# Turning energy, head, row and quantised tiles by DMA instead of on TensorE in a decoder layer

## The diff under test

The high and low halves are now made before the turn, in SBUF: ScalarE writes the high half, GpSimd the low half, into new buffers (`ohl`, `rhl`, `ehl`), and one transposing DMA from SyncE's queue turns both halves. The quantised tile is turned by one DMA straight from `xq` to `xqT`. The turns need no PSUM bank. The row steps are spread by two fp32 transposes of a broadcast column, without the diagonal matrix. All five order lists and the bank assignment are new.

```diff
 # SyncE
+            def turn(dst, t, src, signal):
+                sp.dma_start_transpose(dst[:, :, :, t * P:(t + 1) * P].rearrange("p h c m -> p (h c) m"),
+                                       src.rearrange("p h n -> p (h n)")).then_inc(signal.sem, 16)
+            def turn_heads(s, t):
+                wait(sp, to_lo, s, t + 1)
+                wait(sp, o1_sum, s, 0)
+                wait(sp, e_exp, s // 2, T)
+                turn(oT, t, ohl[:, t, :, :], to_in[t])
+            def turn_rows(s, t):        # tx_lo, x2_sum, cq_lo; x1T <- rhl
...
+            def turn_energies(b, t):    # ta_lo, x2_sum; aT <- ehl
...
+            def turn_quantised(s, t):
+                wait(sp, xq_out, s, t + 1)
+                wait(sp, hp_32, s, 0)
+                wait_for(sp, bo_out, 1)
+                sp.dma_start_transpose(xqT[:, :, t * P:(t + 1) * P], xq[:, t, :]).then_inc(xqT_out[t].sem, 16)
 # TensorE
-            def flip_energies(b, t): ...
-            def flip_heads(s, t): ...
-            def flip_rows(s, t): ...
-            def flip_quantised(s, t): ...
             def project_out(s, t):
-                wait(pe, to_lo, s, t + 1)
+                wait(pe, to_in[t], s, 16)
             def cross(s, t):
-                wait(pe, ta_lo, s // 2, T)
-                wait(pe, tx_lo, s, t + 1)
+                for arrived in ta_in:
+                    wait(pe, arrived, s // 2, T // 2 * 16)
+                wait(pe, tx_in[t], s, 16)
             def spread_steps(s):
-                wait(pe, dg_out, s, 2)
+                wait(pe, a_norm, s, 2)
                 ps = open_bank(("ib", s))
-                for h in range(2):
-                    ins = pe.matmul(ps[:, 0:HALF], ones[:], dg[:, :, h, :], start=h == 0, stop=h == 1)
+                for t in range(2):
+                    tile = 2 * (s % 2) + t
+                    ins = pe.transpose(ps[:, t * P:(t + 1) * P], amax[:, 3, tile:tile + 1].to_broadcast([P, P]), ident[:])
 # ScalarE
             def flip_heads(s, t):
-                wait(act, o1_sum, s, 0)
-                wait(act, e_exp, s // 2, T)
-                flipped(("to", s, t), oT, to_hi)
+                wait(act, o_out, s, NG)
+                wait(act, to_in[t], s, 0)
+                split(ohl[:, t, 0, :].rearrange("p (g d) -> p g d", g=NG), o[:, s % 2, :, t, :], to_hi.sem)
...
 # VectorE, in quantise: dg[:, t, 0, :] and dg[:, t, 1, :] are no longer written; xq is written ahead of the step
-                "ta": lambda b, t: flipped(("ta", b, t), aT, ta_hi, ta_lo),
-                "to": lambda s, t: flipped(("to", s, t), oT, to_hi, to_lo),
-                "tx": lambda s, t: flipped(("tx", s, t), x1T, tx_hi, tx_lo),
 # GpSimd
+            def heads_low(s, t):
+                wait(pool, to_hi, s, t + 1)
+                low(ohl[:, t, 1, :].rearrange("p (g d) -> p g d", g=NG), o[:, s % 2, :, t, :],
+                    ohl[:, t, 0, :].rearrange("p (g d) -> p g d", g=NG), to_lo.sem)
+            def rows_low(s, t):         # rhl from rows
...
+            def energies_low(b, t):     # ehl from e32
...
```

More of the change, by code:

```diff
@@ L35 @@
 VW = 2 * DH + 1
-CONSTS, ALL_CONSTS = 10, 12
+CONSTS, ALL_CONSTS = 8, 10
 DOWN_PARTS = 4
@@ L196 @@
[L196 to L197 removed]
+qp qk0.0.0@0 qk0.0.1@1 qk0.0.3@3 va0.0.0@0 qk0.0.2@2 cp0.1@1 cp0.0@4 va0.0.1@2 bv@0 en0.2@2 en0.1@1 mx0.0.0.2@0
+mx0.0.0.0@4 mx0.0.0.1@3 mx0.0.1.0@5 mx0.0.1.1@6 en0.0@7 qk0.1.0@4 mx0.0.1.2@0 qk0.1.1@7 nm0.0.0@0 mx0.0.3.1@6
+mx0.0.2.1@5 qk0.1.2@3 mx0.0.3.2@0 mx0.0.2.2@7 mx0.0.2.0@1 va0.1.0@4 mx0.0.3.0@2 qk0.1.3@5 st0.0.0.1@4 st0.0.0.0@6
@@ new lines @@
+va0.1.1@2 nm0.0.1@6 st0.0.1.1@3 st0.0.1.0@0 mx0.1.0.1@5 st0.0.0.2@4 mx0.1.0.2@7 mx0.1.0.0@1 mx0.1.0.4@4 mx0.1.0.6@6
+mx0.1.1.7@2 mx0.1.0.3@0 mx0.1.1.0@1 mx0.1.1.5@3 mx0.1.0.7@5 mx0.1.0.5@7 mx0.1.1.4@0 mx0.1.1.1@4 pv0.0.0.0@7
+pv0.0.0.1@7 pv0.0.0.2@7 pv0.0.0.3@7 st0.0.1.2@6 mx0.1.1.3@5 mx0.1.1.2@1 mx0.1.1.6@4 qk1.0.0@6 st0.0.3.0@0 st0.0.2.1@5
+st0.0.3.2@3 st0.0.2.2@1 st0.0.2.0@7 st0.0.3.1@4 pv0.0.1.0@2 pv0.0.1.1@2 pv0.0.1.2@2 nm0.1.0@7 pv0.0.1.3@2 qk1.0.1@6
+mx0.1.3.5@2 mx0.1.2.4@1 mx0.1.2.2@7 mx0.1.2.3@0 mx0.1.2.1@5 mx0.1.2.0@4 st0.1.0.2@4 st0.1.0.4@3 st0.1.0.1@6
@@ new lines @@
+mx0.1.2.6@5 pv0.0.2.0@7 pv0.0.2.1@7 pv0.0.2.2@7 pv0.0.2.3@7 mx0.1.2.5@0 mx0.1.3.7@1 st0.1.0.0@4 mx0.1.3.0@0
+mx0.1.2.7@5 st0.1.0.3@4 pv0.0.3.0@6 pv0.0.3.1@6 st0.1.0.6@7 mx0.1.3.1@3 st0.1.1.0@5 pv0.0.3.2@6 pv0.0.3.3@6
+mx0.1.3.3@0 mx0.1.3.2@3 st0.1.1.1@4 st0.1.0.5@5 mx0.1.3.6@6 mx0.1.3.4@4 pv0.1.0.0@3 st0.1.1.2@0 pv0.1.0.1@3
+st0.1.1.3@4 st0.1.1.5@2 st0.1.1.6@6 nm0.1.1@1 pv0.1.0.2@3 st0.1.1.4@5 pv0.1.0.3@3 qk1.0.2@0 st0.1.3.1@4 st0.1.2.6@5
+st0.1.2.0@1 st0.1.2.4@2 st0.1.2.1@7 st0.1.3.0@6 st0.1.2.2@1 en0.3@0 qk1.0.3@7 pv0.1.1.0@0 mx1.0.0.0@1 mx1.0.1.0@3
@@ new lines @@
+mx1.1.0.1@5 qk1.1.2@1 mx1.1.0.3@6 mx1.1.0.2@5 uu0.0.3@7 cp1.0@3 cp1.1@6 uu0.0.2@2 gg0.0.4@3 mx1.1.0.6@1 st1.0.0.1@5
+uu0.0.5@0 mx1.1.0.5@5 dn0.0.0.0@2 st1.0.0.2@5 nm1.0.1@6 mx1.1.0.7@7 en1.0@1 gg0.0.5@5 mx1.1.1.0@6 qk1.1.3@7
+pv1.0.0.0@6 pv1.0.0.1@6 pv1.0.0.2@6 pv1.0.0.3@6 gg0.0.6@4 st1.0.1.1@5 mx1.1.1.4@1 en1.1@3 st1.0.1.0@0 dn0.0.0.1@2
+ib1@5 mx1.1.1.1@0 dn0.0.0.2@2 mx1.1.1.2@4 st1.0.1.2@3 uu0.0.6@0 gg0.0.7@6 dn0.0.1.0@4 mx1.1.1.6@0 mx1.1.1.3@5
+mx1.1.1.5@7 mx1.1.1.7@3 dn0.0.1.1@4 pv1.0.1.0@5 pv1.0.1.1@5 pv1.0.1.2@5 pv1.0.1.3@5 st1.0.2.0@7 uu0.0.7@1 nm1.1.0@3
@@ new lines @@
+st1.0.2.2@7 dn0.0.1.2@4 mx1.1.2.6@3 st1.0.3.0@1 en1.2@5 mx1.1.2.0@0 mx1.1.2.1@6 dn0.0.0.3@2 mx1.1.2.3@5 mx1.1.2.2@0
+st1.0.2.1@6 dn0.0.1.3@4 en1.3@6 gg0.1.2@7 mx1.1.2.4@4 mx1.1.2.5@1 st1.0.3.1@5 uu0.1.0@0 mx1.1.2.7@5 gg0.1.1@2
+mx1.1.3.2@6 gg0.1.0@4 mx1.1.3.0@3 va1.1.0@1 pv1.0.2.0@3 pv1.0.2.1@3 pv1.0.2.2@3 pv1.0.2.3@3 gg0.1.5@4 st1.0.3.2@2
+uu0.1.1@0 st1.1.0.2@1 mx1.1.3.1@2 gg0.1.4@3 st1.1.0.5@0 uu0.1.3@5 gg0.1.3@6 uu0.1.2@1 va1.1.1@2 st1.1.1.2@1
+pv1.0.3.0@7 pv1.0.3.1@7 pv1.0.3.2@7 pv1.0.3.3@7 dn0.1.0.0@5 mx1.1.3.4@2 mx1.1.3.3@6 dn0.1.0.1@5 st1.1.0.0@6 uu0.1.4@2
@@ new lines @@
+st1.1.3.5@0 st1.1.3.4@3 st1.1.3.2@2 st1.1.2.6@1 qk2.0.3@5 pv1.1.2.3@6 pv1.1.3.0@2 st1.1.3.3@1 xm1.0.0@3 mx2.0.1.0@1
+mx2.0.0.0@5 pv1.1.3.1@2 va2.0.1@0 mx2.0.0.2@7 mx2.0.0.1@3 mx2.0.1.1@5 pv1.1.3.2@2 pv1.1.3.3@2 mx2.0.1.2@3 va2.0.0@6
+xm1.0.1@2 mx2.0.2.2@3 mx2.0.3.2@6 mx2.0.2.0@5 mx2.0.2.1@1 nm2.0.0@0 mx2.0.3.1@7 mx2.0.3.0@4 op1.1.0@2 op1.1.1@1
+qk2.1.0@0 nm2.0.1@6 qk2.1.1@1 st2.0.0.2@0 st2.0.0.1@7 st2.0.1.0@4 st2.0.0.0@2 qk2.1.2@3 qk2.1.3@4 mx2.1.0.1@6
+st2.0.1.1@3 mx2.1.1.0@0 xm1.1.0@1 mx2.1.0.0@4 xm1.1.1@3 mx2.1.0.3@4 mx2.1.0.7@1 mx2.1.0.2@6 gg1.0.0@7 st2.0.1.2@3
@@ new lines @@
+mx2.1.0.4@2 uu1.0.0@5 mx2.1.0.5@6 ib2@3 uu1.0.2@4 st2.0.2.0@3 mx2.1.0.6@2 gg1.0.1@6 cp2.0@3 cp2.1@1 st2.0.2.1@7
+gg1.0.2@0 st2.0.3.0@5 uu1.0.1@2 mx2.1.1.2@7 st2.0.2.2@3 mx2.1.1.1@6 en2.0@1 gg1.0.3@2 gg1.0.5@3 dn1.0.1.0@5
+mx2.1.1.6@1 mx2.1.1.3@0 mx2.1.1.5@7 gg1.0.4@6 mx2.1.1.4@4 mx2.1.1.7@0 uu1.0.3@2 dn1.0.0.0@4 en2.1@1 st2.0.3.1@2
+en2.2@7 nm2.1.0@0 dn1.0.1.1@5 mx2.1.2.0@1 uu1.0.5@0 mx2.1.2.2@2 pv2.0.0.0@1 pv2.0.0.1@1 dn1.0.0.1@4 uu1.0.4@6
+gg1.0.7@3 mx2.1.2.1@7 pv2.0.0.2@1 pv2.0.0.3@1 pv2.0.1.0@6 pv2.0.1.1@6 mx2.1.2.4@0 pv2.0.1.2@6 pv2.0.1.3@6 gg1.0.6@7
@@ new lines @@
+en2.3@2 uu1.0.6@1 dn1.0.0.2@4 mx2.1.2.3@6 uu1.0.7@7 mx2.1.2.5@3 dn1.0.1.2@5 mx2.1.3.0@6 st2.1.0.5@7 st2.0.3.2@0
+dn1.0.0.3@4 dn1.0.1.3@5 st2.1.0.0@4 pv2.0.2.0@2 mx2.1.3.1@0 ib3@3 mx2.1.3.2@1 pv2.0.2.1@2 st2.1.0.1@4 mx2.1.2.6@5
+st2.1.0.2@3 pv2.0.2.2@2 pv2.0.2.3@2 va2.1.0@4 mx2.1.2.7@3 pv2.0.3.0@2 pv2.0.3.1@2 st2.1.0.4@5 pv2.0.3.2@2 pv2.0.3.3@2
+gg1.1.2@3 st2.1.1.3@6 gg1.1.0@0 st2.1.0.3@2 va2.1.1@5 gg1.1.3@4 st2.1.1.2@0 st2.1.0.6@2 gg1.1.1@1 uu1.1.0@7
+pv2.1.0.0@5 pv2.1.0.1@5 pv2.1.0.2@5 pv2.1.0.3@5 mx2.1.3.3@7 uu1.1.2@0 st2.1.1.1@1 uu1.1.1@7 st2.1.1.0@2 op2.0.0@6
@@ new lines @@
+st2.1.1.4@1 mx2.1.3.5@7 mx2.1.3.6@2 uu1.1.3@5 gg1.1.4@6 uu1.1.5@3 pv2.1.1.0@1 gg1.1.5@0 mx2.1.3.4@4 pv2.1.1.1@1
+op2.0.1@5 st2.1.1.5@2 dn1.1.1.0@7 mx2.1.3.7@5 uu1.1.4@4 st2.1.1.6@2 dn1.1.0.0@6 gg1.1.6@3 nm2.1.1@2 uu1.1.6@5
+pv2.1.1.2@1 xm2.0.1@4 st2.1.2.2@5 st2.1.2.4@3 st2.1.3.1@2 st2.1.2.0@0 pv2.1.1.3@1 dn1.1.0.1@6 st2.1.2.3@5 st2.1.2.1@1
+dn1.1.0.2@6 st2.1.3.2@1 st2.1.2.5@5 st2.1.3.0@0 xm2.0.0@3 pv2.1.2.0@2 st2.1.2.6@0 st2.1.3.3@5 pv2.1.2.1@2 qk3.0.1@3
+pv2.1.2.2@2 pv2.1.2.3@2 pv2.1.3.0@1 gg1.1.7@0 qk3.0.0@4 dn1.1.1.1@7 pv2.1.3.1@1 dn1.1.1.2@7 st2.1.3.4@3 uu1.1.7@4
@@ new lines @@
+st2.1.3.6@3 qk3.0.2@2 ib4@4 dn1.1.0.3@6 st2.1.3.5@4 qk3.0.3@2 mx3.0.1.1@4 mx3.0.0.1@6 gg2.0.0@0 gg2.0.5@3 mx3.0.0.0@2
+uu2.0.0@5 pv2.1.3.2@1 mx3.0.0.2@2 pv2.1.3.3@1 uu2.0.4@0 gg2.0.1@6 uu2.0.1@5 mx3.0.1.0@2 dn1.1.1.3@7 uu2.0.2@2
+gg2.0.3@4 gg2.0.2@6 gg2.0.4@7 va3.0.0@5 uu2.0.6@1 uu2.0.3@6 va3.0.1@2 mx3.0.1.2@6 op2.1.1@5 gg2.0.6@0 nm3.0.0@6
+op2.1.0@7 mx3.0.2.0@6 uu2.0.5@2 qk3.1.0@7 st3.0.1.2@5 st3.0.0.2@0 st3.0.1.0@2 st3.0.0.1@3 st3.0.0.0@4 uu2.0.7@1
+gg2.0.7@6 xm2.1.0@3 xm2.1.1@2 mx3.0.2.1@3 mx3.0.3.2@1 st3.0.1.1@6 mx3.0.3.0@0 qk3.1.1@7 mx3.0.2.2@3 qk3.1.2@6
@@ new lines @@
+mx3.0.3.1@3 dn2.0.0.0@5 cp3.0@0 cp3.1@6 nm3.0.1@1 mx3.1.0.1@3 mx3.1.0.0@7 dn2.0.1.0@2 mx3.1.0.4@0 mx3.1.0.5@4
```

(104 more changed lines are left out.)

399 lines of the change are left out of this document (141 added, 258 removed).

## What the kernel has to compute

```python
# attention, 16 heads of 32, causal
Q, K = (x @ Wq.T + bq) * scale, (x @ Wk.T + bk) * scale
V = x @ Wv.T + bv
attn = softmax(where(causal, Q K^T, -inf))
x = layernorm(x + (attn @ V) @ Wo.T + bo)
# cross attention: energies from the context alone
energy = (ctx @ Wq2.T + bq2) @ (ctx @ Wk2.T + bk2).T      # (b, n, m)
x = layernorm(x + x @ softmax(energy).T)                  # einsum bln,bmn->blm
# feed-forward with ternary weights, hidden size 2048
n  = (x - mean) / sqrt(var + 1e-8)
s  = 127 / max|n| per row;  xq = clip(round(s * n), -128, 127) / s
p  = silu(xq @ sign(Wg).T) * (xq @ sign(Wu).T)
x  = layernorm(x + p @ sign(Wd).T)
```

## Baseline

| | |
|---|---|
| median of 3 runs | 644.89 us (644.58 to 645.95) |
| the profiled execution | 643.53 us, span 641.8 us |
| TensorE (PE) busy | 610.5 us, 95% of the span |
| VectorE (DVE) busy | 522.9 us, 81% |
| ScalarE (ACT) busy | 417.3 us, 65% |
| GpSimd (POOL) busy | 339.7 us, 53% |
| DMA queue of SyncE | 44.20 MB, 22.0% of 16 engines |
| the chain that ended last | PE 58%, DVE 14%, SPq 9%, ACT 7%, DMA 4%, POOL 4% |

### One profiled run, no edit

The page is one execution under the profiler, slowest core; times in us unless marked ns, Lnnn a source line. Parts: engine busy times, 40 slices in busy tenths (PEclk is TensorE's granted clock), DMA queues, the critical chain, the costliest instruction groups (busy, mean ns, idle before and its releaser), DMA issues.

```text
span 641.8 us, 14312 instructions
## 1 busy us (share of the span) xinstructions
PE 610.5 (95%) x5356; PEld 414.8 (65%) x5356; DVE 522.9 (81%) x1376; ACT 417.3 (65%) x789; POOL 339.7 (53%) x472
## 2 busy tenths in 40 slices
PE   5899898999999999999999999999999999899996
...
DVE  5678877899988865797999986888896997887875
...
PEclk9898799999999999999999999999999999999999
...
DMA packets 31461, 45.63 MB, mean 71 GB/s; under 512 B 5664, under 2 KB 22560, under 8 KB 29856
## 3 DMA queue, kind: packets, MB, share of 16 engines
q1 hardware_dynamic: 30848, 44.20, 22.0%
...
## 4 chain that ended last, share of the span: by engine, by line
PE 58%; DVE 14%; SPq 9%; ACT 7%; DMA 4%; POOL 4%; issue 3%; POOLq 0%; ACTq 0%; DVEq 0%
PE ps_b L672 20%; PE ps_b L840 13%; PE ps_b L855 12%; SPq L634 8%; PE ps_b L746 4%; PE ps_b L767 3%; DVE ps_b L1118 3%; PE ps_b L776 2%; DMA st<-qk 2%; PE ps_b L729 2%; DVE qk L1100 1%; DMA hp<-in_sgT_dram 1%; ACT ps_b L950 1%; PE ps_b L725 1%; ACT ph L949 1%
## 5 line engine op out<-in xcount | busy, mean ns | idle before, releaser
L1320 POOL TENSOR_TENSOR ph<-p,ph 128x512 f16<-128x512 f32 x96 | 110.1, 1161 | 42.2 <-ACT ph L873 41.9
L1118 DVE CUSTOM_DVE_ANT_0 ps_b<-ps_b,future 128x256 f32<-128x256 f32 (+3 forms) x256 | 118.6, 518 | 14.4 <-PE ps_b L729 10.2
L840 PE MATMUL ps_b<-xqT,sg 128*128 128x256 f16 x1024 | 124.6, 272 | 0.1
L855 PE MATMUL ps_b<-sd,hp 128*128 128x512 fp8e4 x512 | 119.4, 379 | 0.0
L1316 POOL TENSOR_TENSOR hp<-gt,hp 128x512 f16<-128x512 f32 x64 | 73.7, 1159 | 86.3 <-ACT hp L873 86.0
L840 PEld LDWEIGHTS ps_b<-xqT,sg 128*128 128x128 fp8e4 x1024 | 98.2, 98 | 17.1 <-DVE gt L1231 0.7
L672 PE MATMUL ps_b<-xhl,wh 128*128 128x256 f16 x480 | 83.0, 273 | 0.8 <-DVE tops L1118 0.5
L855 PEld LDWEIGHTS ps_b<-sd,hp 128*128 128x128 f16 x512 | 49.0, 98 | 50.0 <-POOL hp L1316 0.7
L1277 POOL TENSOR_SCALAR_AFFINE_SELECT p<-p 128x256 f32<-128x256 f32 (+1 forms) x96 | 45.9, 490 | 49.9 <-ACT p L936 49.3
L936 ACT ACTIVATE p<-ps_b 128x512 f32<-128x512 f32 x96 | 54.7, 603 | 22.4 <-PE ps_b L746 21.8
L672 PE MATMUL ps_b<-xhl,wl 128*128 128x256 f16 x240 | 65.4, 272 | 0.0
...
## 6 DMA issues: line engine op xcount, KB each, us to landing
st<-qk SPq DMA_DIRECT2D x192, 64.0 KB, 2.0
...
```

What stands on the lines that cost most here:

```text
L840: ins = pe.matmul(ps[:, a * HALF:(a + 1) * HALF], sg[:, ("gg", "uu").index(name), c, ht * P:(ht + 1) * P], xqT[:, c, :], start=c == 0, sto ...
L855: ins = pe.matmul(ps[:, :], hp[:, (UNITS * s + n) % HP_SLOTS, h, a, t * P:(t + 1) * P], sd[:, ht, :], start=ht == h == 0, stop=ht == HT - ...
L1118: ins = dve.tensor_tensor_reduce(scores, scores, future[:, S - width:S], 1.0, -3e38, ALU.add, ALU.max, tops[:, g // 2, j:j + 1, g % 2, qt ...
L1320: pool.tensor_tensor(out_, in_, hi, ALU.subtract).then_inc(signal, 1)
```

## On the chip

The kernel now needs 4.0% less time.

The changed kernel took 619.24 us (median of 4 runs, 618.45 to 619.63) against 644.74 us for the kernel before (4 runs, 644.45 to 645.95): a ratio of 0.9596, 95% interval 0.9579 to 0.9613. That is 4% less, 25.5 us. The profiled spans are 617.3 and 641.8 us, 24.5 us apart.

The account below looks back on a forecast made before the run. The prediction took TensorE to bound the kernel wherever the change acts: 644.9 us before, minus 35 us of work leaving TensorE, plus 9 us of new waiting, gives 619 us, with a range of 606 to 650 us.

Parts of the forecast that it names:

- 35 us saved: On TensorE: 192 fp32 transposes, 64 matmuls turning quantised tiles and cheaper spreading of row steps leave, about 35 us together.
- 9 us of new waits: TensorE waiting for turned tiles on their longer way: 1.1 us allowed in each of eight half-batches, 9 us.
- 28.0 + 6.2 us: On TensorE: 28.0 us exclusive busy time of 192 fp32 transposes, 6.2 us of 64 matmuls turning quantised tiles.
- as estimated (3 to 4 us): On SyncE's queue: a transposing transfer lands 3 to 4 us after issue, against 2.0 us for a 64 KB stacking copy.
- The spreading of the row steps over all partitions: On TensorE: 16 matmuls become 16 fp32 transposes of a broadcast column, 2.4 us instead of 3.1, 0.7 us less.
- TensorE bounds the kernel wherever the change acts: Whole kernel: TensorE, busy 610.5 of 641.8 us, sets the pace; VectorE at 81% and GpSimd at 53% do not.
- VectorE's relief was left uncounted: VectorE loses its low halves and two diagonal tiles, so answers TensorE quicker; no time was counted for this.
- GpSimd's 48 subtractions: On GpSimd: 48 added subtractions of 128x512 at 1.16 us, 56 us in all, lifting it to about 395 us, bearable.
- The strongest other way: On the transfer queue: turns occupy it 6 us more each, stacking copies stuck, 56 us of waits, 666 us; slower overall: 0.20.
- the hiding place of the turns: In the new orders: other products stand between a tile's turn and its use, but not everywhere; no separate gain counted.

## Looking back

### Why the prediction was right, and which of its steps were not

The main cause: the change takes some 25 us of turns off TensorE (192 fp32 transposes at 0.11 us and 64 fp16 turns at 0.055 us are 24.6 us), takes 35 us off VectorE, which stood close behind, and sets all lists anew, so that the longer way of a turned tile is hidden and the freed time is closed up. TensorE's busy time fell by 27.0 us and its idle time rose by 2.5 us, which leaves the 24.5 us between the spans. Neither relief does it in the old lists. There, leaving out three quarters of TensorE's turns was worth nothing (ratio 0.9982, 0.9962 to 1.0002), leaving out VectorE's part 1.2% (0.9876), both 1.3% (0.9867, against 0.9596 of the whole change). The changed operations in the old orders took 772 us. And in the new orders, the same number of idle transposes and fp16 products, which nothing reads, put back on TensorE cost 21 us of time. That is most of the gain, and it is what the removed turns are worth there. More idle work on VectorE than the change took off it (56.8 us more busy time against 35.3) cost 42 us, so the new kernel needs VectorE's relief too, but its share of the gain is not measured.

Point by point:

- The predicted time, 619 us, was met (619.24 us), but that it was met so closely is luck: its two largest terms, 35 us saved and 9 us of new waits, were both too big and mostly cancelled. 35 us were to leave TensorE; the steps of the turns in the chain of waits give 24.6 us, and its busy time fell by 27.0 us. The term was summed from the busy times of the groups (28.0 + 6.2 us), where the last turn's 273 ns overlap with the next group; with the same number of turns put back as idle work, the groups again added up to 34.2 us while the engine's busy time rose by 25.1 us. The Trainium skill says in "Perfetto Trace Analysis", section "Identifying the Most-Contended Engine", that matmul busy time is not a good measure of how close TensorE is to its peak, because pipelined instructions "look smaller in the trace". That it is a poor measure shows here too, but the other way round: the groups' busy time was larger than what they cost, 34.2 against 25.1 us.
- 9 us of new waits were allowed, 1.1 in each half-batch; TensorE's idle time rose by 2.5 us, and that in the first 100 us alone (12.9 to 20.7 us), while from 100 to 560 us it fell from 11.8 to 7.1 us. The transfers of tiles with two halves landed 3.1 to 3.3 us after their issue, as estimated (3 to 4 us), but the new lists put enough products in between: waits of matmuls for these tiles came to 1.8 us in the whole kernel.
- The spreading of the row steps over all partitions, now by fp32 transposes, was to save 0.7 us of TensorE; the group is at 3.1 us before and after.
- That TensorE bounds the kernel wherever the change acts was only half true. Before the change, TensorE's 95% and its 58% of the chain hid that the lists hold it to VectorE and to other waits: three quarters of its turns left out moved the time by 0.2%, TensorE's share of the chain fell to 41% and VectorE's rose from 14% to 23%. That VectorE's relief was left uncounted was therefore a missed step, not a cautious one.
- GpSimd's 48 subtractions were priced at 56 us and took 55.4 us; its busy time of 395.0 us is the forecast 395, and it carried them: the whole of it is 64% of the span.
- The strongest other way, transfers that block the stacking copies, did not happen: the issue of a turn holds SyncE's queue for 1.25 us, that of a stacking copy for 0.6 us, the copies land in 2.0 us before and after, and TensorE's matmuls waited for them 6.2 us before (4.9 + 1.3) and 5.9 us after (5.3 + 0.6).
- The new orders entered the prediction only as the hiding place of the turns. They seem to be worth more. With both engines relieved and nothing added, the old orders gave 8.6 us, and by my estimate no more than about 15 us had the last quarter of the turns been left out too; the change gave 26 us. The rest came with the new lists and with what the turns no longer hold: 64 uses of a PSUM bank and 16 copies of ScalarE. These were not taken apart.

What stays open: what new orders would give the old work. It wasn't tried, since the old turns need banks and places that the new lists don't have. With the idle turns put back, the new orders kept only 5 of the 26 us, and VectorE's relief is still in that kernel, which speaks against the orders alone as the cause. It doesn't prove it, since the idle turns stood at other places than the old ones. The new kernel also sets `dynamic_dma_scratch_size=4096` where it is built, which no run tried by itself.
